# Stage two of a two-image low-pass kernel: 128-row products, or two 64-row products side by side, with groups 4 and 5 moved behind pair 23

## The chip, the cores and the metric

The kernel runs as one program on 8 cores of one Trainium2 chip; each core works on its own 2 of 16 images. The metric is the device time of the slowest core, in microseconds (us). A core has TensorE (PE, with PEld for its weight loads), VectorE (DVE), ScalarE (ACT), GpSimd (POOL) and SyncE (SP), which issues most DMAs.

## The reference

For x of 16 images x 64 x 64 positions x 768 channels in float32:

```python
xs = jnp.einsum('bhwc,dc->bhwd', x, W1) + b1     # 768 -> 192 channels
xs = jax.nn.gelu(xs, approximate=False)
xs = fft_low(xs)       # 2-D FFT per channel, centre quarter of the spectrum kept, inverse, real part, abs
xs = jnp.einsum('bhwd,cd->bhwc', xs, W2) + b2    # 192 -> 768 channels
return x + xs
```

## The kernel before, in words

The low-pass is written as two matrix products, one along w (`fw`) and one along h (`fh`), and a small correction (the corner). Float32 operands are split into a high part in fp32r and a rest, also in fp32r; a product is then the sum of high x high, high x low and low x high.

An image has 32 tiles of 128 positions; the kernel takes them in pairs (16 an image) and in groups of four tiles (8 an image, 16 in all). `ORDER` (line 55) is a hand-written list of steps that every engine walks through:

- **A** (a pair of tiles, stage one): ACT copies a tile to `xhi` (`split_x`, line 466), DVE makes `xlo` (line 585), PE multiplies both by `w1` (`mm1`, lines 325 and 326; two banks `ps_h`), DVE sums into `hid` (lines 596, 600), ACT applies Gelu (lines 473, 474), DVE makes `hid_lo` (line 606), PE multiplies by `fw` (`filter_w_pair`, lines 357 to 359), ACT stages the result and writes it to a DRAM buffer `rows` (lines 480, 484). POOL keeps the corner's sum (lines 712 to 717) and, in pairs 8 to 13, makes `w2_lo` (line 725). Which tiles are split in which step is `tiles_in` (line 84); tiles 40 to 42 (`LATE_TILES`) are split in group 3.
- **C**: the corner's products. **Y**: the columns are read back from `rows` in four chunks (`read_cols`, line 251, on SP), PE multiplies them by `fh` (line 386) bank by bank, DVE adds the corner (line 622), ACT takes the absolute value (line 491).
- **B** (a group, stage two): y has 192 channels: 128 in `cols`, 64 in `cols_rest`. ACT makes `y_hi` (line 515) and DVE `y_lo` (line 639) from the 128. From the 64, ACT makes the high part (line 502) and DVE the rest (line 631); both lie in one buffer `y_rest` of 128 partitions, high part in one half and rest in the other, and the weights of these 64 channels stand twice, in both halves. A group has 6 units (`KC`) of 128 output channels x 512 positions. A unit is five products of 128 rows and 512 columns into one of four banks `ps_o`: `rest_products` (lines 404, 405), `hi_products` (412, 413), `lo_product` (420). DVE adds bank, bias and x into x (line 651, `add_unit`), SP stores it in halves of a group (line 239).

x has 10 group slots in SBUF, so groups 10 to 15 are loaded (line 233) into slots 0 to 5 as these have been stored: `reload` (line 246) waits for the stores of a group on SP's queue, between the stores. `SPLIT_IN_B` says in which group the next group's y is split; `REST_IN_A` and `MAIN_IN_A` put the split of group 7 into pairs 24 and 25; `LO_IN_B` puts some `hid_lo` into groups. Order before: pairs 0 to 19 with Y of image one behind pair 19, groups 0 to 3, pairs 20 and 21, group 4, pairs 22 and 23, group 5, pairs 24 to 31, groups 6 and 7 around Y of image two, groups 8 to 15 (here called the last layer).

## Time and profile before

| | |
|---|---|
| median of 3 runs | 283.37 us (283.05 to 284.26) |
| the profiled execution | 282.99 us |
| its span, slowest core (6) | 281.2 us; the eight cores 277.7 to 281.2 |
| PE busy | 269.4 us, 96% |
| DVE busy | 232.1 us, 83% |
| ACT, POOL busy | 133.7 us, 56.4 us |
| DMA | 64.85 MB, mean 231 GB/s |

Spans of lines and times in the rows are microseconds from the span's start, on the slowest core; mean durations are in ns. Records of matmuls overlap one another, so the distance between two starts tells more than a record's length. An idle time in square brackets names who ended it.

### The profile page before, as it was taken

To read this page: it belongs to the slowest core of one execution; us is meant where nothing else is said; L and a number is where in the kernel's file an instruction comes from. 1 tells how busy PE (TensorE), PEld (TensorE's weight loads), DVE (VectorE), ACT (ScalarE), POOL (GpSimd) and SP (SyncE) were. 2 spreads that over 40 slices of the span, in tenths; PEclk is the share of its full clock that TensorE was granted. 3 is DMA by queue.
4 is the path that set the end of the run, shared out by engine and by line. 5 is a ranking of instruction groups with operands and counts; after the bars stand their busy time and mean duration, and the time that the engine had idled before them with its cause. 6 is when DMAs were issued, how large, how long until landed. Compare 5 with 4: busy or idle time off the path is not lost.

```text
span 281.2 us, 4396 instructions; the slowest of 8 cores (277.7 to 281.2 us)
## 1 busy us (share of the span) xinstructions
PE 269.4 (96%) x1559; PEld 242.7 (86%) x1559; DVE 232.1 (83%) x410; ACT 133.7 (48%) x251; POOL 56.4 (20%) x74
## 2 busy tenths in 40 slices
PE   7699999999999899999999999999999999999994
PEld 5598999999999897887989899999889888888882
DVE  3489999999997587988997979996668888888873
ACT  4457766787664583225544537774017522222200
POOL 0005332867435100000221102443100000000000
PEclk9999999999999999999999999999999999999998
DMA  7999999999895400778999978697695276666667
GB/s 172 247 306 288 329 290 256 286 321 220 229 253 144 102 0 22 272 249 293 348 289 309 331 226 328 211 232 181 138 244 202 77 259 225 224 222 228 224 222 228
DMA packets 51557, 64.85 MB, mean 231 GB/s; under 512 B 10832, under 2 KB 47056, under 8 KB 51536
## 3 DMA queue, kind: packets, MB, share of 16 engines
q1 hardware_dynamic: 42832, 58.29, 70.2%
q10 hardware_dynamic: 8704, 6.29, 7.4%
q8 instruction: 12, 0.20, 0.3%
q14 instruction: 9, 0.07, 0.1%
HBM read 33.12 MB, written 31.46 MB: 230 GB/s over the span
## 4 chain that ended last, share of the span: by engine, by line
PE 68%; DVE 14%; DMA 9%; issue 3%; ACT 2%; POOL 1%; SPq 1%; ACTq 0%; DVEq 0%
PE ps_h L325 12%; PE ps_o L404 8%; PE ps_o L412 8%; PE ps_o L405 8%; PE ps_o L413 8%; PE ps_o L386 8%; PE ps_o L420 8%; DVE xlo L585 6%; PE ps_h L326 5%; DMA x<-w1t_dram 3%; DVE hid_lo L606 3%; DMA x<-xt_dram 3%; DMA rows<-filt 2%; DVE hid L596 2%; DVE hid L600 2%
## 5 line engine op out<-in xcount | busy, mean ns | idle before, releaser
L325 PE MATMUL ps_h<-w1s,xhi 128*128 128x384 f32 x360 | 104.4, 358 | 0.2 <-DVE xlo L585 0.2
L326 PE MATMUL ps_h<-w1s,xlo 128*128 128x192 f32 x360 | 90.1, 250 | 0.0
L651 DVE SCALAR_TENSOR_TENSOR x<-ps_o,b_cols,x 128x512 f32<-128x512 f32 x96 | 69.2, 747 | 17.8 <-PE ps_o L420 17.7
L326 PEld LDWEIGHTS ps_h<-w1s,xlo 128*128 128x128 f32 x360 | 68.7, 191 | 0.1
L325 PEld LDWEIGHTS ps_h<-w1s,xhi 128*128 128x128 f32 x360 | 67.5, 188 | 0.9 <-DVE xlo L585 0.8
L585 DVE TENSOR_TENSOR xlo<-x,xhi 128x768 fp32r<-128x768 f32 x60 | 60.4, 1007 | 0.8 <-ACT xhi L466 0.8
L466 ACT ACTIVATE xhi<-x 128x768 fp32r<-128x768 f32 x60 | 49.7, 834 | 18.4 <-PE ps_h L326 9.2
L715 POOL TENSOR_TENSOR diff<-hid 128x192 f32<-128x192 f32 x30 | 21.4, 715 | 117.3 <-ACT hid L474 117.2
L404 PE MATMUL ps_o<-y_rest,w_hi 128*128 128x512 f32 x96 | 38.4, 400 | 0.3 <-DVE x L651 0.3
L412 PE MATMUL ps_o<-y_hi,w_hi 128*128 128x512 f32 x96 | 38.1, 397 | 0.0
L413 PE MATMUL ps_o<-y_hi,w_lo 128*128 128x512 f32 x96 | 38.1, 396 | 0.0
L405 PE MATMUL ps_o<-y_rest,w_lo 128*128 128x512 f32 x96 | 38.0, 396 | 0.0
L420 PE MATMUL ps_o<-y_lo,w_hi 128*128 128x512 f32 x96 | 37.7, 396 | 0.0
L502 ACT ACTIVATE y_rest<-cols_rest 64x256 fp32r<-64x256 f32 x32 | 13.3, 415 | 49.1 <-PE ps_o L420 48.9
L473 ACT ACTIVATE hid_hi<-hid 128x384 fp32r<-128x384 f32 x32 | 16.8, 525 | 36.7 <-DVE hid L600 36.6
L596 DVE TENSOR_TENSOR hid<-ps_h,b_rows 128x192 f32<-128x192 f32 x60 | 21.0, 351 | 6.8 <-PE ps_h L326 6.0
L717 POOL TENSOR_TENSOR corner_acc<-corner_acc,diff 128x192 f32<-128x192 f32 x30 | 24.6, 819 | 2.3
L606 DVE TENSOR_TENSOR hid_lo<-hid,hid_hi 128x384 fp32r<-128x384 f32 x32 | 23.6, 737 | 1.0 <-ACT hid L474 1.0
L404 PEld LDWEIGHTS ps_o<-y_rest,w_hi 128*128 128x128 f32 x96 | 18.1, 188 | 5.0 <-DVE x L651 0.8
L600 DVE TENSOR_TENSOR hid<-ps_h,hid 128x192 f32<-128x192 f32 x60 | 21.1, 352 | 1.1
L412 PEld LDWEIGHTS ps_o<-y_hi,w_hi 128*128 128x128 f32 x96 | 18.1, 188 | 4.6 <-ACT y_hi L515 0.2
L420 PEld LDWEIGHTS ps_o<-y_lo,w_hi 128*128 128x128 f32 x96 | 18.1, 188 | 4.4
(52 smaller groups left out, 296.1 us busy)
## 6 DMA issues: line engine op xcount, KB each, us to landing
out_dram<-x SPq DMA_DIRECT2D x30, 768.0 KB, 5.2
x<-xt_dram SPq DMA_DIRECT2D x29, 768.0 KB, 8.0
rows<-filt ACTq DMA_DIRECT2D x32, 192.0 KB, 6.9
cols<-rows SPq DMA_DIRECT2D x16, 256.0 KB, 8.0
cols_rest<-rows SPq DMA_DIRECT2D x16, 128.0 KB, 7.2
x<-xt_dram SPq DMA_DIRECT2D x8, 192.0 KB, 7.4
out_dram<-x SPq DMA_DIRECT2D x6, 256.0 KB, 3.0
x<-xt_dram SPq DMA_DIRECT2D x2, 384.0 KB, 6.9
```

What stands on the lines that cost most here:

```text
L325: nc.tensor.matmul(h[:, 0:2 * D], hi, w1s[:, k, :], start=k == 0, stop=False)
L326: return nc.tensor.matmul(h[:, D:2 * D], lo, w1s[:, k, 0:D], start=False, stop=k == KC - 1)
L404: nc.tensor.matmul(o[:], w2_hi[:, 1, c], both, start=True, stop=False)
L405: nc.tensor.matmul(o[:], w2_lo[:, 1, c], both, start=False, stop=False)
L412: nc.tensor.matmul(o[:], w2_hi[:, 0, c], hi, start=False, stop=False)
L413: nc.tensor.matmul(o[:], w2_lo[:, 0, c], hi, start=False, stop=False)
L420: nc.tensor.matmul(o[:], w2_hi[:, 0, c], lo, start=False, stop=True).then_inc(s_o, 1)
L466: nc.scalar.activation(xhi[:, t % X_TILES, :, :], x_tile(t), ACT.Copy).then_inc(s_xhi, 1)
L585: nc.vector.tensor_tensor(xlo[:, t % X_TILES, :, :], x_tile(t), xhi[:, t % X_TILES, :, :].bitcast(F32), ALU.subtract).then_inc(s_xlo, 1)
L600: nc.vector.tensor_tensor(h, bank[:, 0:D], h, ALU.add).then_inc(s_pre, 1)
L606: nc.vector.tensor_tensor(hid_lo[:, a % 2, :, :], hid[:, a % 2, :, :], hid_hi[:, a % 2, :, :].bitcast(F32), ALU.subtract).then_inc(s_hlo, 1)
L651: nc.vector.scalar_tensor_tensor(x_unit, ps_o[u % O_BANKS][:].rearrange("p (t n) -> p t n", t=GTILES), b2_cols[:, k:k + 1], x_unit, ALU.ad ...
```

## The change

Stage two's products are issued in tiles of 64 rows for the pairs of units in `ROW_PAIRS`: pairs 2 to 17 (units 4 to 35, groups 0 to 5) and 24 to 45 (units 48 to 91, groups 8 to 15). A pair is unit 2p and unit 2p+1. In its first half, the lower 64 rows of the array work for unit 2p and the upper 64 for unit 2p+1; in its second half the two change places, because both halves of a unit add into one bank. The first halves of two pairs are issued, then their second halves (a quartet). The low weights now multiply the high part of `y_rest` alone; so that it can also be read from the upper partitions there is a second buffer `y_upper`, and ACT writes four pieces instead of two. `y_rest` has the high part in its lower 64 partitions and the rest in its upper 64. The rest is made by POOL (by DVE still for groups 0 and 8). The pairs use six banks (`ps_o` and `ps_h`) in turns of two.

Groups 4 and 5 stand together behind pair 23; tiles 44 to 49 are split one tile later (`DELAYED`), tile 50 in group 4. The two loads of a reload stand apart, the first ahead of the stores of the group before. The third chunk of columns of image one is read ahead of the load of tiles 38 and 39. POOL adds and subtracts the two `hid` tiles directly instead of by `diff`. The last group is stored in five pieces instead of six.

```diff
+ROW_PAIRS = ((2, 12), (12, 18), (24, 46))
+PAIR_BANKED = ((0, 18), (24, 48))
+PAIRS_OF_FIRST, PAIRS_AHEAD_OF_F = 12, 18
+LAST_STORES = ((0, 2), (2, 3), (3, 4), (4, 5), (5, 6))
...
-    + [("A", 20), ("A", 21), ("B", 4, 0, KC), ("A", 22), ("A", 23), ("B", 5, 0, KC)]
+    + [("A", a) for a in range(PAIRS + 4, 24)] + [("B", 4, 0, KC), ("B", 5, 0, KC)]
...
+LATE_AFTER = {(LATE_STEP, 1): LATE_TILES[:2], (LATE_STEP, KC - 1): LATE_TILES[2:], (LATE_STEP + 1, KC - 1): [LATE_TILE + 10]}
+DELAYED = {LATE_TILE // 2: [LATE_TILE + 3], **{LATE_TILE // 2 + n: [LATE_TILE + 2 * n + 2, LATE_TILE + 2 * n + 3] for n in (1, 2, 3)}}
...
-BLOCKS_FIRST = (0, 2, 3)
+BLOCKS_FIRST = (0, 1, 2)
...
+SPLIT_FIRST = (2, 8, 10, 12, 14)
-LO_IN_B = {0: PAIRS + 3, 4: 21, 5: 23}
+LO_IN_B = {0: PAIRS + 3, 4: 23}
-COLS_AFTER = {12: 0, 16: 1}
+COLS_AFTER = {12: 0, 16: 1, 18: 2}
...
+        def o_bank(u):
+            if within(u // 2, PAIR_BANKED):
+                turn = u // 2 + 2 * (u // 2 < PAIRS_AHEAD_OF_F)
+                return (ps_o + ps_h)[2 * (turn % 3) + u % 2]
+            return ps_o[u % O_BANKS]
...
             for b in range(1, ALL_GROUPS - X_SLOTS):
+                reload(X_SLOTS + b - 1, 0)
                 store(b, 0, HALF)
-                reload(X_SLOTS + b - 1)
                 store(b, HALF, KC)
-            reload(ALL_GROUPS - 1)
+                reload(X_SLOTS + b - 1, 1)
+            reload(ALL_GROUPS - 1, 0)
+            reload(ALL_GROUPS - 1, 1)
...
+            def row_products(u, upper):
+                b, k = divmod(u, KC)
+                own, c = slice(DR * upper, DR * (upper + 1)), slice(k * P, (k + 1) * P)
+                rest = y_rest[own, b % 2, :, :, :, :].rearrange("p t w v n -> p (t w v n)")
+                hi, lo = (part[own, b % 2, :, :, :].rearrange("p t w n -> p (t w n)") for part in (y_hi, y_lo))
+                steps = [(w2_hi[own, 1, c], rest), (w2_hi[own, 0, c], hi), (w2_lo[own, 0, c], hi), (w2_hi[own, 0, c], lo)]
+                if u % 2 == 0 and not upper:
+                    steps.insert(1, (w2_lo[own, 1, c], rest))
+                if u % 2 == 1 and upper:
+                    steps.insert(1, (w2_lo[own, 1, c], y_upper[own, b % 2, :, :, :, :].rearrange("p t w v n -> p (t w v n)")))
+                return steps
+
+            def row_half(p, second):
+                b, k = divmod(2 * p, KC)
+                units = (2 * p + 1, 2 * p) if second else (2 * p, 2 * p + 1)
+                if second:
+                    for half in s_row:
+                        pe.wait_ge(half, row_pairs_up_to(p))
+                if not second:
+                    wait_for_banks(2 * p)
...
+                count = HALF + 1 if second else HALF + 2
+                for step in range(count):
...
+                    for upper in range(2):
+                        w, y = row_products(units[upper], upper)[step]
+                        ins = nc.tensor.matmul(o_bank(units[upper])[:], w, y, start=step == 0 and not second, stop=step == count - 1 and second,
+                                               tile_position=(DR * upper, 0))
+                        if step == count - 1:
+                            ins.then_inc(s_o if second else s_row[upper], 1)
+
+            def row_quartet(p):
+                row_half(p, False)
+                row_half(p + 1, False)
+                row_half(p, True)
+                row_half(p + 1, True)
...
-                for v in range(2):
-                    own = slice(v * DR, (v + 1) * DR)
-                    ins = nc.scalar.activation(y_rest[own, b % 2, :, :, v, :], y_of(cols_rest, g)[own], ACT.Abs)
-                ins.then_inc(s_yrest_hi, 1)
+                lower, upper = slice(0, DR), slice(DR, P)
+                nc.scalar.activation(y_rest[lower, b % 2, :, :, 0, :], y_of(cols_rest, g)[lower], ACT.Abs)
+                nc.scalar.activation(y_upper[upper, b % 2, :, :, 1, :], y_of(cols_rest, g)[upper], ACT.Abs).then_inc(s_yrest_hi, 1)
+                nc.scalar.activation(y_rest[lower, b % 2, :, :, 1, :], y_of(cols_rest, g)[upper], ACT.Abs)
+                nc.scalar.activation(y_upper[upper, b % 2, :, :, 0, :], y_of(cols_rest, g)[lower], ACT.Abs).then_inc(s_yrest_hi, 1)
...
+            def split_rest(b, pairs):
+                pool.wait_ge(s_acc, pairs)
+                for v in range(2):
+                    own = slice(v * DR, (v + 1) * DR)
+                    pool.wait_ge(s_yrest_hi, 2 * b + 1 + v)
...
+                    nc.gpsimd.tensor_tensor(y_rest[DR:P, b % 2, :, :, v, :], y_of(cols_rest, b % GROUPS)[own],
+                                            (y_rest, y_upper)[v][own, b % 2, :, :, v, :].bitcast(F32), ALU.subtract).then_inc(s_yrest, 1)
```

## Rows read from the trace of the kernel before

**Rows 1.** The page: busy time, share and instructions; busy tenths in 40 slices.

```profile
PE 269.4 (96%) x1559; PEld 242.7 (86%) x1559; DVE 232.1 (83%) x410; ACT 133.7 (48%) x251; POOL 56.4 (20%) x74
...
PEclk9999999999999999999999999999999999999998
```

**Rows 2.** The page: chain that ended last, share of the span by engine.

```profile
PE 68%; DVE 14%; DMA 9%; issue 3%; ACT 2%; POOL 1%; SPq 1%; ACTq 0%; DVEq 0%
```

**Rows 3.** Groups by line: count, then busy us, mean ns, idle before, releaser.

```profile
L651 DVE SCALAR_TENSOR_TENSOR x<-ps_o,b_cols,x 128x512 f32<-128x512 f32 x96 | 69.2, 747 | 17.8 <-PE ps_o L420 17.7
...
L585 DVE TENSOR_TENSOR xlo<-x,xhi 128x768 fp32r<-128x768 f32 x60 | 60.4, 1007 | 0.8 <-ACT xhi L466 0.8
...
L404 PE MATMUL ps_o<-y_rest,w_hi 128*128 128x512 f32 x96 | 38.4, 400 | 0.3 <-DVE x L651 0.3
...
L606 DVE TENSOR_TENSOR hid_lo<-hid,hid_hi 128x384 fp32r<-128x384 f32 x32 | 23.6, 737 | 1.0 <-ACT hid L474 1.0
...
L631 DVE TENSOR_TENSOR y_rest<-cols_rest,y_rest 64x256 fp32r<-64x256 f32 x32 | 13.7, 429 | 1.0
L502 ACT ACTIVATE y_rest<-cols_rest 64x256 fp32r<-64x256 f32 x32 | 13.3, 415 | 49.1 <-PE ps_o L420 48.9
...
L725 POOL TENSOR_TENSOR w_lo<-x,w_hi 128x256 fp32r<-128x256 f32 x6 | 7.3, 1214 | 0.0
```

**Rows 4.** Chain in order of time, last layer: start us, us, what.

```profile
219.65 0.24 PE ps_o L404
...
268.85 0.24 PE ps_o L404
```

**Rows 5.** Timeline, group 2, TensorE: start us, us, engine line, out<-in.

```profile
118.42 0.39 PE L404 MATMUL ps_o<-y_rest,w_hi 128*128 128x512 f32 x1
118.42 0.19 PEld L405 LDWEIGHTS ps_o<-y_rest,w_lo 128*128 128x128 f32 x1
...
118.65 0.40 PE L405 MATMUL ps_o<-y_rest,w_lo 128*128 128x512 f32 x1
```

**Rows 6.** Timeline, stage one, TensorE: a weight load, its matmul, the next load.

```profile
41.18 0.19 PEld L325 LDWEIGHTS ps_h<-w1s,xhi 128*128 128x128 f32 x1
41.27 0.36 PE L325 MATMUL ps_h<-w1s,xhi 128*128 128x384 f32 x1
41.29 0.19 PEld L326 LDWEIGHTS ps_h<-w1s,xlo 128*128 128x128 f32 x1
```

**Rows 7.** Timeline, group 0, TensorE.

```profile
110.12 0.50 PE L404 MATMUL ps_o<-y_rest,w_hi 128*128 128x512 f32 x1 [0.33 <-DVE x L651]
```

**Rows 8.** Timeline, pairs 25 and 26: VectorE and TensorE.

```profile
172.31 1.16 DVE L631 TENSOR_TENSOR y_rest<-cols_rest,y_rest 64x256 fp32r<-64x256 f32 x2
...
174.40 0.44 PE L357 MATMUL ps_f<-hid_hi,fw_hi 128*128 128x384 f32 x1 [0.43 <-DVE hid_lo L606]
...
178.54 0.44 PE L357 MATMUL ps_f<-hid_hi,fw_hi 128*128 128x384 f32 x1
```

**Rows 9.** Timeline, pairs 20 and 21: VectorE and TensorE.

```profile
135.91 0.36 DVE L600 TENSOR_TENSOR hid<-ps_h,hid 128x192 f32<-128x192 f32 x1
...
136.10 0.36 PE L357 MATMUL ps_f<-hid_hi,fw_hi 128*128 128x384 f32 x1
...
136.65 0.34 PE L325 MATMUL ps_h<-w1s,xhi 128*128 128x384 f32 x1
...
140.05 0.36 PE L357 MATMUL ps_f<-hid_hi,fw_hi 128*128 128x384 f32 x1
```

**Rows 10.** Timeline, pairs 20 and 21: the issue of group 11's loads, ACT's wait.

```profile
130.68 0.81 SPq L233 DMA_DIRECT2D x<-xt_dram  x2
...
135.87 0.85 ACT L466 ACTIVATE xhi<-x 128x768 fp32r<-128x768 f32 x1 [5.41 <-DMA x<-xt_dram]
```

**Rows 11.** Chain in order of time, end of image one: start us, us, what.

```profile
71.88 7.57 DMA x<-xt_dram
...
88.22 4.34 DMA cols_rest<-rows
```

More of the change, by code:

```diff
@@ L200, in lowpass_kernel @@
         s_yrest = sem("y_rest_ready")
+        s_yrest_y = sem("y_rest_of_first_group_ready")
         s_o = sem("out_unit_done")
+        s_row = [sem(f"{half}_row_products_done") for half in ("lower", "upper")]
         s_add = sem("out_unit_added")
@@ L219, in y_bank_of, with within, row_pairs_up_to @@
             return (cols_rest if rest else cols)[:, 4 * m:4 * (m + 1), :], int(rest)
+        def within(p, ranges):
+            return any(first <= p < end for first, end in ranges)
+        def row_pairs_up_to(p):
+            return sum(min(p + 1, end) - first for first, end in ROW_PAIRS if p >= first)
+        def o_bank(u):
[3 more added lines that the diff above has]
+            return ps_o[u % O_BANKS]
         def y_parts(b):
@@ L244, in store_group, with reload @@
                 store(b, HALF, KC)
-            def reload(g):
+            def reload(g, pair):
                 sp.wait_ge(s_out[g % X_SLOTS], 2 * 16)
-                load(2 * g)
-                load(2 * g + 1)
+                load(2 * g + pair)
             def read_cols(i, c):
@@ L308, in _ @@
                 store_group(b)
-            for k in range(KC):
-                store(ALL_GROUPS - 1, k, k + 1)
+            for first, end in LAST_STORES:
+                store(ALL_GROUPS - 1, first, end)
             for s in range(X_SLOTS):
-                stores = sum(KC if b == ALL_GROUPS - 1 else 2 for b in range(s, ALL_GROUPS, X_SLOTS))
+                stores = sum(len(LAST_STORES) if b == ALL_GROUPS - 1 else 2 for b in range(s, ALL_GROUPS, X_SLOTS))
                 sp.wait_ge(s_out[s], 16 * stores)
@@ new lines, in row_half @@
+            def row_half(p, second):
[6 more added lines that the diff above has]
+                    wait_for_banks(2 * p)
+                    if k == 0:
+                        pe.wait_ge(s_yrest_hi, 2 * (b + 1))
+                        wait_for_rest(b)
+                count = HALF + 1 if second else HALF + 2
+                for step in range(count):
+                    if not second and k == 0 and step == 2:
+                        pe.wait_ge(s_yhi, y_parts_before(b + 1))
+                    if not second and k == 0 and step == count - 1:
+                        pe.wait_ge(s_ylo, y_parts_before(b + 1))
+                    for upper in range(2):
[4 more added lines that the diff above has]
+                            ins.then_inc(s_o if second else s_row[upper], 1)
@@ L448, in _ @@
                     for k in range(*blocks):
+                        p = (KC * n + k) // 2
+                        if within(p, ROW_PAIRS):
+                            if p % 2 == 0 and k % 2 == 0:
+                                row_quartet(p)
+                            continue
                         if k not in early:
@@ L574, in _ @@
                 elif step == "B":
+                    if n == LATE_STEP:
+                        for t in LATE_TILES[:2]:
+                            split_x(t)
                     if blocks[0] == 0 and n in SPLIT_IN_B:
@@ L640, in split_main @@
                                             y_hi[:, b % 2, :, w, :].bitcast(F32), ALU.subtract).then_inc(s_ylo, 1)
-            def split_y(b):
-                for v in range(2):
-                    split_rest(b, v)
-                split_main(b)
             def add_unit(b, k):
                 u = KC * b + k
-                dve.wait_ge(s_o, u + 1)
+                dve.wait_ge(s_o, u + 1 if not within(u // 2, ROW_PAIRS) else 2 * (u // 2) + 2)
                 x_unit = x[:, b % X_SLOTS, :, k, :]
-                nc.vector.scalar_tensor_tensor(x_unit, ps_o[u % O_BANKS][:].rearrange("p (t n) -> p t n", t=GTILES), b2_cols[:, k:k + 1], x_unit, ALU.add, ALU.add).then_inc(s_add, 1)
+                nc.vector.scalar_tensor_tensor(x_unit, o_bank(u)[:].rearrange("p (t n) -> p t n", t=GTILES), b2_cols[:, k:k + 1], x_unit, ALU.add, ALU.add).then_inc(s_add, 1)
             nc.vector.memset(y_hi[:, 0, :, :, :].bitcast(F32), 0.0).then_inc(s_zero, 1)
@@ L679, in _ @@
                         hid_lo_pair(n)
-                    if n - 1 in REST_IN_A:
-                        for v in range(2):
-                            split_rest(REST_IN_A[n - 1], v)
                     if n - 1 in MAIN_IN_A:
@@ L694, in _ @@
                     for k in range(*blocks):
+                        if k == 0 and n in SPLIT_FIRST:
+                            split_main(SPLIT_IN_B[n])
                         add_unit(n, k)
@@ L697, in _, with corner_pair @@
                             hid_lo_pair(LO_IN_B[n])
-                        if k == min(n, 1) and n in SPLIT_IN_B:
-                            split_y(SPLIT_IN_B[n])
-                        if k >= HALF and n == LATE_STEP:
-                            split_x(LATE_TILES[k - HALF])
+                        if k == min(n, 1) and n in SPLIT_IN_B and n not in SPLIT_FIRST and n != LATE_STEP:
+                            split_main(SPLIT_IN_B[n])
+                        for t in LATE_AFTER.get((n, k), ()):
+                            split_x(t)
+                        if n == LATE_STEP and k == 3:
+                            split_main(SPLIT_IN_B[n])
         @block.gpsimd
         def _(pool):
-            for a in range(ALL_PAIRS):
+            def corner_pair(a, rests):
                 pool.wait_ge(s_gelu, a + 1)
+                if rests:
+                    pool.wait_ge(s_yrest, 2 * rests)
                 i, q = divmod(a, PAIRS)
```

95 lines of the change are left out of this document (73 added, 22 removed).

## The prediction

> **What bounds the kernel now.** I read the page's busy shares first: TensorE (PE) is busy 96% of the span at granted clock 1.0 (the 2.4 GHz level) nearly everywhere [rows 1]. A busy share says little of who is late, so the chain of waits came next: 68% of the span is PE, only 14% VectorE (DVE) and 9% DMA [rows 2]. Then the groups by line show where PE's time lies: each of the five products of stage two (lines 404, 405, 412, 413, 420) runs 96 times [rows 3], 480 matmuls of 512 columns. A record says 0.40 us, but the records overlap; the true price is the distance of starts. In the last layer the chain goes from one line-404 product at 219.65 to another at 268.85 with nothing but PE between: 42 units of five products in 49.20 us, or **0.2343 us a product** [rows 4]. So stage two is 480 x 0.2343 = 112.5 us, bound by how many products PE streams. In stage one PE needs 3.95 us a pair of tiles [rows 9].
>
> **The change, part by part.** All sums are against the profiled execution's own 282.99 us (span 281.2 and 1.8 around it); the median of the runs, 283.37, is 0.4 higher.
>
> *64-row products.* The product `w2_lo` times `y_rest` (line 405) streams 128 rows, of which the lower-order half is not needed. Cut into halves of 64 rows, a unit needs six half-height products of `y_hi` and `y_lo` and three of `y_rest` (the high part with both weights, the low part with one), 9 in all and 18 a pair of units, issued two by two on the two halves of the array: 9 steps where 10 products stood. `ROW_PAIRS` holds 10 + 6 + 22 = 38 of 48 pairs. No row shows how long a step takes. The low end is 512 columns at 2.4 GHz, 0.213 us; the high end, if the halves run one behind the other, is 2 x 0.2343 = 0.469. I take 0.2343, the full-height product, which streams the same 512 columns from the same 128 partitions. The condition is that weights arrive: a step has two loads instead of one. Today a load starts when the matmul before it starts, both on all rows, and the next matmul follows 0.23 later [rows 5]; in stage one a load is followed by its matmul after 0.09 and by the next load after 0.11 [rows 6]. Two loads, 0.22, fit under 0.2343 with little to spare. Saving: 38 x (10 - 9) x 0.2343 = **-8.9**. Each 0.01 us on the step costs 38 x 9 x 0.01 = 3.4.
>
> The Trainium skill (TensorE: Matmul & The Clock Gate, Part 3: Packing small matmuls) says matmuls on different row tiles run concurrently, starting some 4 ns apart; by it a step would be an estimated 0.238 and the saving 7.5. No run here shows it yet.
>
> *Going in and out of 64-row tiles.* Six times. Not shown before; the nearest row: a record outlasts its slot by 0.40 - 0.23 = 0.16 [rows 5], which an engine that must empty first would have to see through. I take 6 x 0.16 = **+1.0**; low end 0 (hidden under a wait), high end a whole record each, 6 x 0.40 = 2.4. [...]
>
> *Banks in pairs, halves of a quartet.* The second half of a pair waits for both first halves (`s_row`); the other pair's first half, 5 steps or 1.17 us, stands between, so nothing. The third pair on needs its bank's adds 4 + 5 steps = 2.1 us after they may start; they take 2 x 0.75 = 1.5 [rows 3]. Nothing, but only 0.6 of cover. Two extra banks at unit 0 remove the wait of PE for an add at 110.12: **-0.3** [rows 7].
>
> *`y_rest` low part from DVE to POOL; four ACT pieces instead of two.* DVE loses 28 x 0.43 us [rows 3]. In the last layer that buys nothing, as DVE waits for PE there (17.7 us ahead of line 651). ACT gains 2 x 0.415 a group, under its 49 us of idling before that line. POOL: nearest is its 128x256 subtraction, 1.21 us [rows 3]; two of that behind ACT's first two pieces end 0.83 + 2.42 = 3.3 us after the group before ended, and the earliest need is a quartet (18 steps) and a first half (5) later, 5.4 us. Nothing; if POOL took twice that, about 0.7 a group would show. In pair 25, though, the two pieces on DVE (1.16) hold up `hid_lo`, PE idles 0.43, and the next pair takes 4.14 instead of 3.95, 0.19 more [rows 8, 9]: **-0.6**.
>
> *Groups 4 and 5 behind pair 23, tiles split one later.* Pairs 20 to 23 now run in one piece. A pair on DVE is two `hid` tiles (4 x 0.35), `hid_lo` 0.74 and two `xlo` of 1.0 [rows 3], 4.1 us against PE's 3.95, so a lag isn't made up. DVE enters with one: at 136.27 it ended the first tile's sums, PE took the bank at 136.65, 0.38 later [rows 9]. `xlo` for the first tile of a pair now stands behind the `hid_lo` of that step: two sums, `hid_lo` and `xlo` are 2.45 us where one tile's products and the filter products of PE last 2.25 (0.55 for the filter, half of 3.95 - 0.55 for a tile), so 0.2 to 0.3 a pair, and at the entry 0.6. I take **+1.5** (0 to 4). The upper end is the loads: the loads of group 11 were issued at 130.68 because the stores of group 1 landed only then, and ACT waited 5.4 us for the data, unharmful as PE had group 4 in reserve [rows 10]. With one load instead of two ahead of group 1's second store I estimate the first half some 2 us earlier, while pair 22 now starts 8 us after group 3 (near 138) instead of 15 (near 148).
>
> *SP's and POOL's order in image one.* The third chunk of columns is read ahead of the load of tiles 38 and 39. The path to the first column products is the load at 71.88, then the split and the rows written behind it, and the read at 88.22 [rows 11]; a load behind SP's wait comes up to 4 us later, but its split stands behind the row write on ACT. 0 (-1.5 to +2). POOL's two corner operations stay two of 128x192: 0. One store fewer at the end lies beside earlier products: 0.
>
> Sum: -8.9 + 1.0 - 0.3 - 0.6 + 1.5 = -7.3; 275.7, or **276.1** on the median's footing. Best ends: -8.9 - 0.3 - 0.6 - 1.5, so 272. Worst ends of the side terms: -8.9 + 2.4 + 4 + 2 - 0.9 = -1.4, so 282.
>
> **The rivals.**
> 1. *Weights bind the step (slower).* Place: every 64-row step. In stage one twelve times two loads and two matmuls take 140.05 - 136.65 = 3.40 us, 0.283 each [rows 9], though they stream 576 columns that at 0.2343 per 512 need only 0.264. At 0.283 the pairs cost 38 x (9 x 0.283 - 2.343) = +7.8, with the side terms (+1.6) 292.8. It decides from a step of 0.256 on. For: 0.22 of 0.234 is thin. Against: there the stall follows the short matmul; here both are long. Chance 0.05.
> 2. *Halves don't overlap.* Step 0.469: 38 x (4.217 - 2.343) = +71.2, about 356. Nothing in the trace excludes it. Chance 0.03.
> 3. *A load waits for its own half's matmul.* Then a step is 0.234 + 0.11 = 0.344: +28.6, about 314. Against: today's loads start under a matmul on all rows [rows 5]. Chance 0.03. It is the rule of the Trainium skill (TensorE: Matmul & The Clock Gate, Part 3) that a load overlaps matmuls in flight only in another row group; this trace disagrees with it for full-height ones.
> 4. *Given back in pairs 20 to 23*, by late loads or DVE: +5 where I take 1.5, 279.6. For: ACT waited 5.4 us for group 11 even with the later need [rows 10]. Chance 0.15.
> 5. *A shorter step*, 0.213: 38 x (2.343 - 1.920) = -16.1, 269. Chance 0.04.
> 6. *Nothing comes of it*: adds bind the quartets (a bank's 0.6 of cover gone through POOL slowing DVE), 282 to 285. Chance 0.04.
>
> **How the numbers follow.** My forecast, steps at full rate with small side terms, has 0.66. Faster by over 0.5% (about what a measurement of this kernel can tell from no change; below 281.95) are it, rival 5 and nine tenths of rival 4: 0.83; slower are rivals 1 to 3: 0.11; the rest, 0.06, within. The range, 272 to 282, takes the forecast's ends and rival 4 and leaves out rivals 1, 2, 3, 5 and 6, 0.19.
>
> **What would show it.** Right: two half-height records starting together and steps 0.234 apart, 2.11 us a pair in the last layer, which shrinks by 5 us; no idle PE at pair 25; DVE waiting for PE through the last layer; a gap of 0.1 to 0.2 at each of the six changes; PE idle some 1.5 us in pairs 20 to 23. Wrong: steps over 0.256, weight loads back to back, halves that start 0.2 apart, ACT waiting for `x` with PE idle behind it, or PE waiting for an add in quartets.

## The result, and the profile after

The changed kernel is **slower**, by 1.2 to 2.2%: 289.36 us median of 6 runs (286.56 to 289.74), beside 283.80 of 6 runs before (283.05 to 284.72). The ratio is 1.0171, with a 95% interval of 1.0123 to 1.0218. The profiled execution took 286.56 us, the least of the six; its slowest core is core 5 with a span of 284.7, and the eight cores lie between 278.7 and 284.7, where before they lay between 277.7 and 281.2. Ratios compare runs in the chip's fast state alone, while medians are of all runs; the profiled execution, from which all rows and stages of a run are read, was in the fast state too, but for e2_groups_apart, whose rows alone settle nothing.

The page of the changed kernel, its busy row, the granted clock in 40 slices, the chain by engine and by line, and two groups of section 5:

```profile
PE 266.6 (94%) x1863; PEld 239.1 (84%) x1863; DVE 219.5 (77%) x382; ACT 147.4 (52%) x283; POOL 78.9 (28%) x102
...
PEclk9999999999997999999997999999999999999998
...
PE 73%; DMA 10%; DVE 9%; ACT 2%; issue 2%; SPq 2%; ACTq 0%; DVEq 0%
PE ps_h L357 19%; PE ps_o L520 18%; DMA x<-xt_dram 10%; PE ps_h L520 9%; PE ps_h L358 9%; PE ps_o L422 6%; DVE xlo L705 3%; DVE x L766 2%; PE ps_f L393 2%; PE ps_f L394 1%; PE ps_f L395 1%; PE ps_o L449 1%; DVE hid_lo L726 1%; PE ps_o L458 1%; PE ps_o L450 1%
...
L357 PE MATMUL ps_h<-w1s,xhi 128*128 128x384 f32 x360 | 108.2, 367 | 5.6 <-DVE xlo L705 4.1
...
L580 ACT ACTIVATE xhi<-x 128x768 fp32r<-128x768 f32 x60 | 49.9, 835 | 29.1 <-DMA x<-xt_dram 25.5
```

Against [rows 1, 2]: DVE is relieved as planned (232.1 to 219.5 us). But loads of x are now 10% of the chain, where the whole of DMA was 9%. ACT idles 25.5 us waiting for x (9.1 before). PE, which must never wait here, idles 4.1 us ahead of line 357 for a split that such a load made late. And the clock row, which had one slice below 9 (the last), has two more, the 13th and the 22nd, at 85 and 150 us.

The time by stage shows where it went. Each stage runs from the first start of its PE products to the first start of the next stage's, read from each core's trace; the figures are medians over the 8 cores, in us, so a row's terms need not add up to its span.

| kernel | image one, to Y | Y | groups 0-3 | pairs 20-23 | groups 4, 5 | pairs 24-31 | groups 6, 7 | Y of image two | last layer to end | span |
|---|---|---|---|---|---|---|---|---|---|---|
| before | 90.59 | 10.90 | 28.98 | 15.87 | 14.05 | 32.42 | 12.66 | 10.64 | 62.93 | 279.05 |
| after | 93.73 | 10.63 | 26.44 | 20.77 | 12.84 | 33.48 | 12.66 | 10.64 | 59.87 | 281.95 |
| difference | +3.14 | -0.27 | -2.54 | +4.90 | -1.21 | +1.06 | 0 | 0 | -3.06 | +2.90 |

The three stages with 64-row products gain 6.8 us; three others lose 9.1. The slowest core has it worse: core 5 spends 23.54 in pairs 20 to 23, 7.7 more than core 6 did before (15.88). The cores lie between 17.78 and 23.54 there, and before all of them were within 15.87 to 15.94. The slowest core makes the time, so the time loses more than the medians of the cores do.

**The 64-row steps.** The timeline of TensorE and its loads in the last layer of the changed kernel (core 5), then of TensorE where the mode changes, in and out:

```profile
250.59 0.40 PE L520 MATMUL ps_h<-y_hi,w_hi 64*128 64x512 f32 x2
250.60 0.19 PEld L520 LDWEIGHTS ps_h<-y_hi,w_lo 64*128 64x128 f32 x2
250.83 0.40 PE L520 MATMUL ps_h<-y_hi,w_lo 64*128 64x512 f32 x2
250.83 0.19 PEld L520 LDWEIGHTS ps_h<-y_lo,w_hi 64*128 64x128 f32 x2
251.06 0.39 PE L520 MATMUL ps_h<-y_lo,w_hi 64*128 64x512 f32 x2
...
227.08 0.39 PE L465 MATMUL ps_o<-y_lo,w_hi 128*128 128x512 f32 x1
227.40 0.50 PE L520 MATMUL ps_o<-y_rest,w_hi 64*128 64x512 f32 x2
227.74 0.39 PE L520 MATMUL ps_o<-y_rest,w_lo 64*128 64x512 f32 x1
...
274.02 0.39 PE L520 MATMUL ps_o<-y_lo,w_hi 64*128 64x512 f32 x2
274.35 0.50 PE L449 MATMUL ps_o<-y_rest,w_hi 128*128 128x512 f32 x1
274.68 0.40 PE L450 MATMUL ps_o<-y_rest,w_lo 128*128 128x512 f32 x1
```

A record "x2" holds the two halves, which start together; the next step follows 0.23 later (250.59, 250.83, 251.06), the same distance as a full-height product's before [rows 4, 5]. Both loads of a step start with the matmuls of both halves in flight, and nothing waits for them. That the halves start together agrees with the Trainium skill (TensorE: Matmul & The Clock Gate, Part 3: Packing small matmuls). A sentence in the same part, that a load overlaps matmuls in flight only where the row group differs, doesn't agree with this trace: the loads at 250.60 and 250.83 run under matmuls on all rows; the exception that the part names, a load into a background weight buffer, would fit, and no run here tells. Going in, two starts are 0.32 and 0.34 apart where 0.234 would stand; going out 0.33 and 0.33. A change of mode thus costs some 0.2 us, six of them an estimated 1.2. That agrees with the Trainium skill (TensorEngine Tiling (Array Packing), Key Properties), by which a change drains the engine.

**The late loads.** SP's queue in the changed kernel (core 5): for each group of image two the first load, the stores of the group before, the second load; then the same loads before (core 6), of which the one at 130.68 stands in [rows 10]:

```profile
119.72 0.33 SPq L263 DMA_DIRECT2D x<-xt_dram  x1
120.10 1.20 SPq L269 DMA_DIRECT2D out_dram<-x  x2
121.35 1.86 SPq L263 DMA_DIRECT2D x<-xt_dram  x1
132.30 0.33 SPq L263 DMA_DIRECT2D x<-xt_dram  x1
132.68 1.21 SPq L269 DMA_DIRECT2D out_dram<-x  x2
133.93 1.53 SPq L263 DMA_DIRECT2D x<-xt_dram  x1
144.55 0.34 SPq L263 DMA_DIRECT2D x<-xt_dram  x1
...
182.60 0.81 SPq L263 DMA_DIRECT2D x<-xt_dram  x2
```

```profile
118.47 1.33 SPq L233 DMA_DIRECT2D x<-xt_dram  x2
...
141.04 0.81 SPq L233 DMA_DIRECT2D x<-xt_dram  x2
...
175.51 0.81 SPq L233 DMA_DIRECT2D x<-xt_dram  x2
```

A load into a slot waits for the stores of the group that was there, and the next stores stand behind it on the same queue. Six groups go through this chain. Before, the first issues run from 118.47 to 175.51: 57.0 us over five cycles, 11.4 a group. After, from 119.72 to 182.60: 62.9, or 12.6 (median of the cores 12.2). Each load of these chains is released by the landing of a store; one cycle after, from 157.71 to 170.04, is held by PE as well, as the stores of group 4 in it wait for adds. PE's groups 0 to 3 became 2.5 us shorter; the chain did not follow.

What the lateness does, in ACT's and TensorE's timeline and the chain of waits of core 5:

```profile
126.16 1.58 ACT L580 ACTIVATE xhi<-x 128x768 fp32r<-128x768 f32 x2 [5.18 <-DMA x<-xt_dram]
134.13 1.58 ACT L580 ACTIVATE xhi<-x 128x768 fp32r<-128x768 f32 x2 [4.13 <-DMA x<-xt_dram]
146.66 0.84 ACT L580 ACTIVATE xhi<-x 128x768 fp32r<-128x768 f32 x1 [4.03 <-DMA x<-xt_dram]
...
148.54 0.44 PE L357 MATMUL ps_h<-w1s,xhi 128*128 128x384 f32 x1 [3.29 <-DVE xlo L705]
...
133.93 12.70 DMA x<-xt_dram
```

The second load of group 11, issued at 133.93 behind the two stores of group 2, lands 12.70 us later. ACT takes the tile at 146.66, DVE splits it, and PE stands for 3.29 us. Before, ACT waited longer for the same group, 5.41 [rows 10], and nobody noticed, since PE had group 4 to do.

**Image one.** The chain, then SP's queue, ACT's wait for tile 38 (of pair 19) and PE's wait behind it (core 5); last, SP's two loads for tiles 36 to 39 before (core 6):

```profile
76.08 8.30 DMA x<-xt_dram
...
94.21 10.72 PE ps_o L422 x96
```

```profile
73.39 1.33 SPq L291 DMA_DIRECT2D cols_rest<-rows  x2
...
76.08 1.88 SPq L263 DMA_DIRECT2D x<-xt_dram  x1
...
84.40 0.84 ACT L580 ACTIVATE xhi<-x 128x768 fp32r<-128x768 f32 x1 [3.85 <-DMA x<-xt_dram]
...
87.88 0.45 PE L393 MATMUL ps_f<-hid_hi,fw_hi 128*128 128x384 f32 x1 [2.58 <-DVE hid_lo L726]
```

```profile
71.88 0.82 SPq L233 DMA_DIRECT2D x<-xt_dram  x2
```

The third chunk of columns now goes first, at 73.39, and the load of tiles 38 and 39 behind it is issued at 76.08. Before, it was the second of the two loads at 71.88, issued at 72.26. ACT waits 3.85 us for it, and all that ACT does next comes later: PE stands 2.58 us for `hid_lo` of pair 17. The order of PE puts Y behind pair 19, which this load feeds, so Y waits too.

### The profile page after: what moved, and what is told of

Its sections match the earlier page's. It is cut to its first block, busy times and chain, and to the rows that moved or that the text cites. A ratio compares the mean times of both kernels' runs of the same rounds, so it can differ in the third digit from the quotient of the medians.

```text
span 284.7 us, 5102 instructions; the slowest of 8 cores (278.7 to 284.7 us)
## 1 busy us (share of the span) xinstructions
PE 266.6 (94%) x1863; PEld 239.1 (84%) x1863; DVE 219.5 (77%) x382; ACT 147.4 (52%) x283; POOL 78.9 (28%) x102
## 4 chain that ended last, share of the span: by engine, by line
PE 73%; DMA 10%; DVE 9%; ACT 2%; issue 2%; SPq 2%; ACTq 0%; DVEq 0%
PE ps_h L357 19%; PE ps_o L520 18%; DMA x<-xt_dram 10%; PE ps_h L520 9%; PE ps_h L358 9%; PE ps_o L422 6%; DVE xlo L705 3%; DVE x L766 2%; PE ps_f L393 2%; PE ps_f L394 1%; PE ps_f L395 1%; PE ps_o L449 1%; DVE hid_lo L726 1%; PE ps_o L458 1%; PE ps_o L450 1%
## 5 line engine op out<-in xcount | busy, mean ns | idle before, releaser
L580 ACT ACTIVATE xhi<-x 128x768 fp32r<-128x768 f32 x60 | 49.9, 835 | 29.1 <-DMA x<-xt_dram 25.5
L766 DVE SCALAR_TENSOR_TENSOR x<-ps_o,b_cols,x 128x512 f32<-128x512 f32 x68 | 47.6, 744 | 11.6 <-PE ps_o L520 7.2
L833 POOL TENSOR_TENSOR corner_acc<-corner_acc,hid 128x192 f32<-128x192 f32 x30 | 21.6, 721 | 79.7 <-ACT hid L588 79.7
L852 POOL TENSOR_TENSOR y_rest<-cols_rest,y_rest 64x256 fp32r<-64x256 f32 x14 | 10.4, 745 | 84.4 <-ACT y_upper L616 60.8
L766 DVE SCALAR_TENSOR_TENSOR x<-ps_h,b_cols,x 128x512 f32<-128x512 f32 x28 | 19.8, 744 | 10.7 <-PE ps_h L520 8.8
L835 POOL TENSOR_TENSOR corner_acc<-corner_acc,hid 128x192 f32<-128x192 f32 x30 | 25.1, 836 | 2.4
L520 PE MATMUL ps_o<-y_rest,w_hi 64*128 64x512 f32 x104 | 21.0, 399 | 0.1
L520 PE MATMUL ps_o<-y_hi,w_lo 64*128 64x512 f32 x104 | 20.7, 393 | 0.0
L520 PE MATMUL ps_o<-y_lo,w_hi 64*128 64x512 f32 x104 | 20.7, 393 | 0.0
L520 PE MATMUL ps_o<-y_hi,w_hi 64*128 64x512 f32 x104 | 20.7, 393 | 0.0
L588 ACT ACTIVATE hid<-hid 128x384 f32<-128x384 f32 x32 | 16.3, 508 | 0.0
L759 DVE TENSOR_TENSOR y_lo<-cols,y_hi 128x512 fp32r<-128x512 f32 (+2 forms) x20 | 11.8, 591 | 5.4 <-ACT y_hi L630 3.8
```

Source lines behind the costliest of these rows:

```text
L520: ins = nc.tensor.matmul(o_bank(units[upper])[:], w, y, start=step == 0 and not second, stop=step == count - 1 and second, tile_position=( ...
L580: nc.scalar.activation(xhi[:, t % X_TILES, :, :], x_tile(t), ACT.Copy).then_inc(s_xhi, 1)
L766: nc.vector.scalar_tensor_tensor(x_unit, o_bank(u)[:].rearrange("p (t n) -> p t n", t=GTILES), b2_cols[:, k:k + 1], x_unit, ALU.add, ALU.a ...
L833: nc.gpsimd.tensor_tensor(corner_acc[:, 0:D], corner_acc[:, 0:D], hid[:, a % 2, 0, :], ALU.add).then_inc(s_half, 1)
L835: nc.gpsimd.tensor_tensor(corner_acc[:, 0:D], corner_acc[:, 0:D], hid[:, a % 2, 1, :], ALU.subtract).then_inc(s_acc, 1)
```

## The experiments

Three chips: e1 to e4, e5 to e8 and e9 to e12, each with runs of the kernel before beside them (medians 285.80, 287.45 and 283.09 us), but no trace of it there: the stages before are those above. The stage table of all, without groups 6 and 7 and Y of image two, which no run moves by more than 0.2:

| kernel | image one | Y | groups 0-3 | pairs 20-23 | groups 4, 5 | pairs 24-31 | last layer | span |
|---|---|---|---|---|---|---|---|---|
| e1_chunk_late | 92.76 | 10.71 | 26.44 | 23.21 | 12.84 | 33.95 | 59.87 | 282.50 |
| e2_groups_apart | 96.88 | 10.63 | 26.44 | 17.70 | 16.75 | 36.20 | 59.91 | 288.75 |
| e3_loads_first | 96.84 | 10.64 | 26.43 | 21.70 | 15.14 | 33.14 | 59.90 | 287.20 |
| e4_no_stores | 96.03 | 10.63 | 26.44 | 17.57 | 12.84 | 32.57 | 59.86 | 279.50 |
| e5_control | 96.59 | 10.63 | 26.44 | 22.92 | 12.85 | 35.18 | 59.87 | 287.75 |
| e6_last_layer_only | 93.21 | 10.94 | 28.26 | 15.78 | 14.04 | 33.05 | 59.84 | 278.95 |
| e7_rows_order_of_before | 92.94 | 10.71 | 26.44 | 18.73 | 14.05 | 32.49 | 59.93 | 279.20 |
| e8_order_only | 91.88 | 10.94 | 28.98 | 18.62 | 14.48 | 33.23 | 62.94 | 284.85 |
| e9_last_layer_spread_stores | 90.80 | 10.94 | 28.26 | 15.77 | 14.05 | 32.47 | 59.24 | 275.20 |
| e10_order_of_before_no_stores | 91.32 | 10.71 | 26.44 | 16.27 | 14.04 | 32.47 | 59.89 | 275.40 |
| e11_no_stores_tiles_early | 96.05 | 10.64 | 26.44 | 17.33 | 12.85 | 33.15 | 59.86 | 279.45 |
| e12_old_store_order | 90.95 | 10.71 | 26.45 | 20.69 | 14.37 | 33.85 | 59.89 | 280.70 |

**e1_chunk_late**: the changed kernel with the third chunk of image one where it stood before.

```diff
-COLS_AFTER = {12: 0, 16: 1, 18: 2}
+COLS_AFTER = {12: 0, 16: 1}
```

> The changed kernel, only the third chunk of columns of image one is read behind the load of tiles 38 and 39 again. Theory (that load lands late because it is issued some 4 us later behind the four reads): the first column product comes at about 90.6 us on the median core again instead of 93.7, and the run is 2 to 3.5 us below the changed kernel's 289.4 (286 to 287.5). Rival (the later start comes from POOL's new corner operations or from the spread of the cores): first column product stays at 93 to 94 and the time at 289.

Measured: 289.92 us median of 4, before 285.80 on this chip; ratio 1.0163 (1.0043 to 1.0283). Y starts at 92.8, and at 96.0 to 96.9 in e2 to e4, which have the chunk early and ran beside it. The same pair on the other chips: 96.6 (e5) and 92.9 (e7), 96.05 (e11) and 90.95 (e12). So the chunk costs 3 to 5 us at that place. The expected fall of the time, to 286 to 287.5, did not come: the ratio to the kernel before is that of the changed kernel, and pairs 20 to 23 took 23.2. Why the gain was lost there this run doesn't show; the chain of loads begins with the stores of group 0 and so should have come earlier as well.

**e2_groups_apart**: groups 4 and 5 back behind pairs 21 and 23 and in 128-row products, tiles 44 to 50 split as early as before, the loads still ahead of the stores.

```diff
-ROW_PAIRS = ((2, 12), (12, 18), (24, 46))
+ROW_PAIRS = ((2, 12), (24, 46))
...
-    + [("A", a) for a in range(PAIRS + 4, 24)] + [("B", 4, 0, KC), ("B", 5, 0, KC)]
+    + [("A", 20), ("A", 21), ("B", 4, 0, KC), ("A", 22), ("A", 23), ("B", 5, 0, KC)]
...
-LO_IN_B = {0: PAIRS + 3, 4: 23}
+LO_IN_B = {0: PAIRS + 3, 4: 21, 5: 23}
...
```

> The changed kernel, with the order of before around pairs 20 to 23 (group 4 behind pair 21, group 5 behind pair 23, in 128-row products), so 32 instead of 38 pairs of units in 64-row tiles; loads stay ahead of stores. Theory (late loads of groups 10 to 12 behind the stores in one queue): pairs 20 to 23 take about 16 us instead of 20.8, groups 4 and 5 14.0 instead of 12.8, pairs 24 to 31 about 32.4; time about 289.4 - 4.8 + 1.2 - 1.0 = 284.8. Rival (DVE is the bound there, by tiles split one later): partly the same; rival (banks shared between ps_h and the units): pairs 20 and 21 still 1 us longer.

Measured: 293.45 us, ratio 1.0203 (1.0042 to 1.0363). The expectation, 284.8, missed: with SP's new order and the early chunk left in, the kernel stays slower than before. In this execution pairs 20 to 23 took 17.70, but groups 4 and 5 16.75 and pairs 24 to 31 36.20, as if the wait had moved to where the next group is needed; e7 and e8 show more surely that shorter groups alone, and the order alone, make the loads late.

**e3_loads_first**: both loads of a group ahead of both stores.

```diff
                 reload(X_SLOTS + b - 1, 0)
+                reload(X_SLOTS + b - 1, 1)
                 store(b, 0, HALF)
                 store(b, HALF, KC)
-                reload(X_SLOTS + b - 1, 1)
```

> The changed kernel, both loads of a reload ahead of both stores of the group before, instead of one ahead and one behind. Theory (data of tiles 46 and 47 wait in the queue behind the stores of group 2): pairs 20 to 23 fall from 20.8 to 16.5 to 18 us; some of it may come back as later loads of tiles 48 to 51, under groups 4 and 5; time 285.5 to 287.5. Rival (DVE or the order of splits binds pairs 20 to 23): stays at 20 to 21 us, time 289.

Measured: 293.43 us, ratio 1.0290 (1.0209 to 1.0372); pairs 20 to 23 at 21.70, groups 4 and 5 at 15.14. This missed too (16.5 to 18 expected): a load put earlier puts the next stores later, and groups 4 and 5, at 12.84 in the changed kernel, now wait as well.

**e4_no_stores**: no stores of groups 0 to 3, so that a load waits only for the adds that precede it.

```diff
-                sp.wait_ge(s_out[g % X_SLOTS], 2 * 16)
+                if g - X_SLOTS <= 3:
+                    sp.wait_ge(s_add, KC * (g - X_SLOTS + 1))
+                else:
+                    sp.wait_ge(s_out[g % X_SLOTS], 2 * 16)
...
-            store_group(0)
...
-                store(b, 0, HALF)
-                store(b, HALF, KC)
...
+                if b > 3:
+                    store_group(b)
...
```

> The changed kernel without the stores of groups 0 to 3 (their part of the output is left out); reloads of their slots wait for the adds alone. Theory (late loads): pairs 20 to 23 take 16 to 17 us and ACT no longer waits for x between 120 and 150 us; what remains over 15.9 is the price of the order itself on DVE. Rival (DVE, tiles split one later): 19 to 21 us.

Measured: 283.76 us, one run. Pairs 20 to 23 take 17.56 to 17.61 on every core, with no wait of ACT for x among them; 16 to 17 was expected. So of the 4.90 that the stage lost, 3.20 (20.77 - 17.57) are loads behind stores, and 1.70 (17.57 - 15.87) remain without them, the price of the order itself. Pairs 24 to 31 fall to 32.57 as well.

**e5_control**: the changed kernel once more, on the second chip.

> The changed kernel as it is, on the chip of the runs beside it: the time of the changed kernel there, 286 to 294, pairs 20 to 23 about 21 us, first column product 3 us later than before.

Measured: 293.20 us beside 287.45, ratio 1.0246 (1.0180 to 1.0313): slower here too.

**e6_last_layer_only**: 64-row products in the last layer alone; order, splits, SP's order and chunk as before.

```diff
-ROW_PAIRS = ((2, 12), (12, 18), (24, 46))
-PAIR_BANKED = ((0, 18), (24, 48))
+ROW_PAIRS = ((24, 46),)
+PAIR_BANKED = ((24, 48),)
...
-COLS_AFTER = {12: 0, 16: 1, 18: 2}
+COLS_AFTER = {12: 0, 16: 1}
...
```

> Only groups 8 to 15 in 64-row tiles (pairs of units 24 to 45); groups 0 to 7, the order, SP's queue and image one as before; POOL makes the low part of y_rest and the two corner operations stay as changed. Theory (64-row steps cost what a product did, and groups 0 to 5 can't profit because the chain of stores and reloads paces image two): up to the last layer as before, the last layer 59.9 instead of 62.9 us, the time 2.5 to 4.5 us below before. Rival (64-row tiles cost something elsewhere, in the clock or the tail): no more than 1 us below before.

Measured: 283.96 us median of 10, before 287.45; ratio 0.9923 (0.9876 to 0.9970), some 2.2 us by the ratio, where 2.5 to 4.5 were expected. Pairs 20 to 23 keep their 15.78 and the last layer its gain. Groups 0 to 3 take 28.26 instead of 28.98 though they have no 64-row product and no extra banks here.

**e7_rows_order_of_before**: 64-row products in groups 0 to 3 and the last layer; order, SP's order and chunk as before (e2 with the following).

```diff
-COLS_AFTER = {12: 0, 16: 1, 18: 2}
+COLS_AFTER = {12: 0, 16: 1}
...
-                reload(X_SLOTS + b - 1, 0)
                 store(b, 0, HALF)
+                reload(X_SLOTS + b - 1, 0)
+                reload(X_SLOTS + b - 1, 1)
                 store(b, HALF, KC)
-                reload(X_SLOTS + b - 1, 1)
```

> 64-row tiles in groups 0 to 3 and 8 to 15, with the order of before around pairs 20 to 23, SP's order of loads and stores of before and the third chunk behind the load of tiles 38 and 39. Theory (a reload cycle of some 11 to 12 us a group, store and load of 3.1 MB, paces groups 10 to 15): groups 0 to 3 are 2.5 us shorter, and pairs 20 to 31 with groups 4 and 5 give back 1 to 2.5 of it as waits for x; time 2.5 to 5 us below before, close to the run with the last layer alone. Rival (SP's new order is what delays the loads): nothing given back, 5.5 to 6.5 below before.

Measured: 285.96 us median of 10, ratio 0.9952 (0.9904 to 1.0001): some 1.4 us below before, where 2.5 to 5 were expected, and not told apart from no change. This is the cleanest view of the cause: groups 0 to 3 give 2.54 us (28.98 to 26.44), and pairs 20 to 23 take 2.86 back (15.87 to 18.73), with the order of steps and of SP's queue as before. On core 2 the loads are issued from 115.24 to 171.09, 11.2 us a group, and on the median core 11.4: the cycle of before, though PE is 2.5 us faster ahead of it.

**e8_order_only**: the kernel before, with groups 4 and 5 behind pair 23 and nothing else.

```diff
-    + [("A", 20), ("A", 21), ("B", 4, 0, KC), ("A", 22), ("A", 23), ("B", 5, 0, KC)]
+    + [("A", a) for a in range(PAIRS + 4, 24)] + [("B", 4, 0, KC), ("B", 5, 0, KC)]
...
-LO_IN_B = {0: PAIRS + 3, 4: 21, 5: 23}
+LO_IN_B = {0: PAIRS + 3, 4: 23}
```

> The kernel before with one change: groups 4 and 5 together behind pair 23 (128-row products, tiles split as before, SP's order as before). Theory (the order asks for groups 11 and 12 some 7 to 14 us earlier than the reloads can bring them): pairs 20 to 23 take 18 to 22 us instead of 15.9, time 2 to 6 us above before. Rival (the order is harmless, the 64-row groups 0 to 3 or the tiles split later made the wait): 15.9 to 17 us and the time of before.

Measured: 294.07 us, ratio 1.0291 (1.0210 to 1.0372): the new order makes the kernel slower by itself, with no 64-row product in it. ACT's waits for loads in this kernel, on core 3 and then on core 4, and SP's queue on core 4:

```profile
137.74 0.85 ACT L466 ACTIVATE xhi<-x 128x768 fp32r<-128x768 f32 x1 [7.08 <-DMA x<-xt_dram]
151.24 0.84 ACT L466 ACTIVATE xhi<-x 128x768 fp32r<-128x768 f32 x1 [6.71 <-DMA x<-xt_dram]
```

```profile
132.11 0.85 ACT L466 ACTIVATE xhi<-x 128x768 fp32r<-128x768 f32 x1 [4.51 <-DMA x<-xt_dram]
141.94 0.85 ACT L466 ACTIVATE xhi<-x 128x768 fp32r<-128x768 f32 x1 [1.41 <-DMA x<-xt_dram]
...
183.74 0.84 ACT L466 ACTIVATE xhi<-x 128x768 fp32r<-128x768 f32 x1 [3.93 <-DMA x<-xt_dram]
...
151.72 0.53 SPq L239 DMA_DIRECT2D out_dram<-x  x1
152.68 1.57 SPq L233 DMA_DIRECT2D x<-xt_dram  x2
```

Core 3 has its tile at 137.74 and takes 22.43 us for pairs 20 to 23; core 4 has it at 132.11 and takes 15.89, the time of before. But core 4 pays later: it takes 36.97 us for pairs 24 to 31, where before every core took 32.4. No core keeps its time. The order has taken away the reserve, and it does one thing more: in SP's queue the loads of group 13 stand behind the first store of group 4, which now comes only after pair 23. On core 4 the stores that these loads need had landed at 148.3; the loads were issued at 152.68, behind the store at 151.72.

**e9_last_layer_spread_stores**: e6 with the stores of group 14 in units 0 to 3 and 4 and 5, for the tail.

```diff
-            for b in range(7, ALL_GROUPS - 1):
+            for b in range(7, ALL_GROUPS - 2):
                 store_group(b)
+            store(ALL_GROUPS - 2, 0, 4)
+            store(ALL_GROUPS - 2, 4, KC)
```

> The run with the last layer alone, with the stores of group 14 cut into units 0 to 3 and 4 to 5 instead of halves, so that less is left to store behind the last quartet. Theory (the tail, 1.3 us longer than before from the last add to the end, is a backlog of stores): tail 0.4 to 0.9 us shorter, time 3 to 4.5 us below before. Rival (the tail is the latency of one store): tail unchanged, time as with the last layer alone.

Measured: 279.65 us median of 6, before 283.09; ratio **0.9845** (0.9789 to 0.9901): faster than the kernel before by 1.0 to 2.1%, where the changed kernel is slower. The last layer takes 0.6 less than in e6, as expected. Pair 25 in the timeline of core 0 (VectorE's split, then TensorE's first filter products of two pairs):

```profile
172.03 1.29 DVE L696 TENSOR_TENSOR xlo<-x,xhi 128x768 fp32r<-128x768 f32 x1 [0.39 <-ACT xhi L576]
...
171.68 0.36 PE L389 MATMUL ps_f<-hid_hi,fw_hi 128*128 128x384 f32 x1
...
176.38 0.44 PE L389 MATMUL ps_f<-hid_hi,fw_hi 128*128 128x384 f32 x1 [0.30 <-DVE hid_lo L717]
```

From one to the other are 4.70 us, with PE idle 0.30 for `hid_lo`, although the `y_rest` pieces that held up DVE there [rows 8] are gone: DVE now waits 0.39 for ACT. The pair ahead takes 4.01, so the two need 8.71 us; before they needed 8.68 (4.54 and 4.14).

**e10_order_of_before_no_stores**: e7 with the edit of e4, so without the stores of groups 0 to 3.

> 64-row tiles in groups 0 to 3 and 8 to 15 with the order of before, but groups 0 to 3 are not stored (their part of the output is left out), so reloads wait for adds alone. Theory (what groups 0 to 3 save is lost to the reload cycle and nothing else): pairs 20 to 23 take 15.8 to 16.2 us instead of 18.7, groups 4 and 5 14.0. Rival (shared banks or DVE's lag cost it): 17.5 us or more.

Measured: 278.26 us, one run. Pairs 20 to 23 take 16.27 instead of 18.73 (15.8 to 16.2 expected), with everything else as in e7. What e7 gave back was the chain of stores and loads.

**e11_no_stores_tiles_early**: e4 with tiles 44 to 50 split when they were before.

```diff
...
-    if a in DELAYED:
-        return DELAYED[a]
...
-                    if n == LATE_STEP + 1:
-                        split_x(IN_B4)
```

> The changed kernel without the stores of groups 0 to 3 (their part of the output is left out) and with tiles 44 to 50 split as early as before. Theory (the 1.7 us that the changed order cost without late loads, 17.6 against 15.9, come from splitting tiles one later): pairs 20 to 23 take 15.8 to 16.3 us. Rival (DVE's lag from group 3 makes them): 17 us or more.

Measured: 284.41 us, one run; pairs 20 to 23 take 17.33 beside 17.57. I had laid the 1.70 of e4 on the later splits; they are 0.24 of it. The rest, in the waits by source and in TensorE's first filter products of pairs 20 and 21 (core 2):

```profile
PE ps_h L520 <- DVE hid L718: 0.8, 1, 0.8
...
132.00 0.36 PE L393 MATMUL ps_f<-hid_hi,fw_hi 128*128 128x384 f32 x1
136.38 0.36 PE L393 MATMUL ps_f<-hid_hi,fw_hi 128*128 128x384 f32 x1
```

The quartet of group 4 now uses the `ps_h` banks, and PE waits 0.8 us until DVE has read the last tile out of one (a wait that the prediction didn't have); the first pair takes 4.38 us instead of the 3.95 of [rows 9], from DVE's lag at the entry. Together 1.2 of the 1.46 that remain; of the other 0.2 no row was shown.

**e12_old_store_order**: the changed kernel with SP's order and the chunk of before.

```diff
-COLS_AFTER = {12: 0, 16: 1, 18: 2}
+COLS_AFTER = {12: 0, 16: 1}
...
-                reload(X_SLOTS + b - 1, 0)
                 store(b, 0, HALF)
+                reload(X_SLOTS + b - 1, 0)
+                reload(X_SLOTS + b - 1, 1)
                 store(b, HALF, KC)
-                reload(X_SLOTS + b - 1, 1)
```

> The changed kernel with SP's order of loads and stores of before and the third chunk behind the load of tiles 38 and 39; groups 4 and 5 together in 64-row tiles. Theory (the reload cycle paces it whichever way the loads stand): pairs 20 to 23 still take 20 to 23 us, time 1 to 3.5 us above before. Rival (the new order of loads and stores was the fault): pairs 20 to 23 17.5 to 18.5 us, time 3 us or more below before.

Measured: 288.56 us, before 283.09; ratio 1.0169 (1.0093 to 1.0245), some 4.8 us above before, where 1 to 3.5 were expected. Pairs 20 to 23 take 20.69, as after. Loads ahead of stores or behind them: neither brings the loads in time.

## Why the prediction was wrong

The prediction's terms, against the medians of the cores:

| term | predicted | measured | from |
|---|---|---|---|
| 38 pairs, one product less each, with six changes of mode | -7.9 | -7.5 | groups 0-3: 28.26 (e6) to 26.44; groups 4, 5: 14.05 to 12.84; last layer, first unit to the start of the last add: 58.85 (before, core 6) to 54.43 (after, core 5) |
| bank wait in group 0 | -0.3 | -0.7 | groups 0-3: 28.98 to 28.26 in e6, where no bank is added |
| pair 25 | -0.6 | 0 | pairs 24-31: 32.42 to 32.47 in e9 and e10 (33.05 in e6) |
| pairs 20 to 23 in one piece, tiles later | +1.5 (0 to 4) | +4.9 | 15.87 to 20.77 |
| pairs 24 to 31, late loads | not in the sum | +1.1 | 32.42 to 33.48 |
| image one, order on SP | 0 | +3.1, Y -0.3 | 90.59 to 93.73 |
| tail after the last add | 0 | +1.3 | 3.33 (before, from 277.09 + 0.75) to 4.65 (e6) |

The measured terms make +1.9; the forecast made -7.3. The median spans differ by 2.9, the slowest cores by 3.5 (284.7 and 281.2), as the slowest takes 23.54 in pairs 20 to 23 where the median core takes 20.77. The medians of the runs differ by 5.6: the median run lies 2.8 above the profiled one, where before it lay 0.8 above, and no trace shows where these 2.0 are.

**What held.** The step is 0.234 us with two halves and two loads in it, so rivals 1, 2, 3 and 5 (0.283, 0.469, 0.344 and 0.213) are out, and rival 6 too: PE does not wait for adds through the quartets. The wait at unit 0 is gone, but not through the two banks to which the prediction put it: e6 has none there, and PE doesn't wait for an add in its group 0 either. The price of a mode change, 0.16 predicted, is 0.2. Of the order's own cost in pairs 20 to 23, 1.5 was predicted and 1.7 measured (e4), but that is in part luck: the later splits, from which the prediction worked most of it out, are 0.24; DVE's lag at the entry is 0.4, the bank wait of group 4's quartet, which it didn't have, 0.8, and 0.2 stay open.

**The step that failed: pairs 20 to 23, "the upper end is the loads".** I named the loads, put them at the end of a range and priced the middle by DVE; rival 4, with its +5 and a chance of 0.15, was what came in this stage (+4.9; by itself it would still have left 279.6). Two things were wrong in that step. First, I estimated the first half of group 11 "some 2 us earlier", as it had one load less ahead of it; it was issued at 132.30, not before 130.68 but after, since the load waits for the landing of a store that is issued straight behind the load of the group before, and this cycle is some 11 to 13 us a group with either order within (e3, e12). Second, I let the 2.5 us saved in groups 0 to 3 count in the sum, though the next thing that PE needs comes from a chain that those products don't set. e7 shows this alone: -2.54, then +2.86. e10, without the stores, has 0.4 left of it. The row that says so was in view: ACT waited 5.41 us for group 11 already before [rows 10], "unharmful as PE had group 4 in reserve"; the change used that reserve up. What in the chain sets the 11 us, the rate at which DMA moves a group's stores and loads or the waits between them, no run was made to tell apart. The rows point to the rate: in e7 on core 2, from 115 to 160 us, the DMA engines are busy 0.91 to 0.99 of each stretch of 10 to 12 us, at 302 to 318 GB/s. PE's order also holds it at one place, the first store of group 4 (e8).

**Image one, predicted 0, came as +3.1.** The bounds were -1.5 to +2. The prediction held that the split of the delayed tile stands behind the row write on ACT, and so has cover. It did stand there, but the issue of that write was over at 80.95 (80.58 and 0.37), and ACT then stood 3.85 us for the load; Y stands behind the pair concerned. The load was issued 3.8 us later (76.08 instead of 72.26), and on the median core +3.1 came through. The chunk alone does it: e1, without it, has Y at 92.8, and its neighbours with it at 96.0 to 96.9. The first of the two dark slices of the clock row, at 85 us, lies right behind this wait.

**The tail, predicted 0, came as +1.3.** The likely reason: adds come in bursts, as four units of a quartet end close together, and the stores of group 14 and 15 pile up behind the last add. In e9 the tail is 4.05 (e6: 4.65), so 0.6 of it lies in how the stores of group 14 are cut; the rest no run has tried.

**Pair 25, predicted -0.6, came as 0.** The DVE pieces are gone; ACT's four pieces, from 165.56 to 167.25 on core 0 of e9, now stand ahead of `xhi`, and DVE waits for it. That they are all of it is argued, not shown. The prediction gave ACT 49 us of idle time as cover, which is the idle time of the last layer and not of that pair.

The two large misses, +3.4 beyond the 1.5 in pairs 20 to 23 and +3.1 in image one, take the forecast from -7.3 to -0.8; the small ones (tail +1.3, pairs 24 to 31 +1.1, pair 25 +0.6) turn the sign. Without the order, the 64-row products of groups 0 to 5 and the chunk, the last layer's part alone gives its gain (e6, e9).

## What to carry to other kernels

A gain in a stage counts only as far as the next thing that the bounding engine needs arrives earlier too: follow a chain of stores, slot reuse and loads to its own cycle time before a shorter stage is put in the sum, and try it by leaving the stores out. A wait that harms nobody in the profile is a measure of how much reserve is left; a change of order that uses that reserve must be charged with the whole wait. Cover is to be named at the very pair where the work moves, not from an engine's idle time over the whole span.
